# Moving two result additions behind the input statistics and a gating product in a Flamingo-style kernel

## The chip, the cores and the metric

The kernel runs on one core of one Trainium2 chip. The metric is the time of the whole program on the device in microseconds (us). In the profile PE is TensorE, PEld its weight load, DVE VectorE, ACT ScalarE, POOL GpSimd and SP SyncE, which here only issues DMAs.

## The reference, cut to what matters

The input x has shape (16, 128, 256), the context c the same. The result is two residual blocks, one behind the other:

```
x = x + tanh(g_xattn) * hyena(layernorm(x), k, bias, c, c)
x = x + tanh(g_ffn)   * ffn(layernorm(x), gate_w, up_w, down_w, scales)

hyena: per head group of 8 rows: kv[i,j] = v[i] * c[j]
       y = causal convolution of kv with k along the 256 positions, plus bias * kv
       out[j] = sum over i of y[i,j] * c[i]
ffn:   hidden = silu(x gate_w^T * gate_s) * (x up_w^T * up_s)   (704 wide)
       out    = hidden down_w^T * down_s
```

## The kernel before, in words

The 16 x 128 rows of x are laid out as 16 tiles of 128 rows by 256 columns (a tile is one head group h of all batches). A tile passes through two stages.

**First block.** DVE takes the statistics of the input row (`statistics1`: bn_stats, bn_aggr, two column operations, the last of which raises `moments1_ready`), POOL raises variance plus epsilon to the power -1/2 (`inverse_std1`), ACT centers and scales (`center1`, `normalize1`), and v and c are split into a high and a low part for the fast matmul format (`v_high` on ACT, `v_low` on POOL, the same for c). SP copies the parts into stacked operands (`stack_c`, `stack_v`). PE computes score products in three waves (`scores(h, w)`) into four PSUM banks; DVE multiplies three of the banks with a Toeplitz tile of k (`mask_most`, L866), while ACT copies the fourth out (`take_quarter`, L588) and POOL multiplies that one (`mask_quarter`, L415). PE then sums over the inner rows (`mix`, L1106). The bias term is summed by PE in `sum_skip` (L1133) and multiplied by DVE in `skip_product` (L881). `residual1` (L892) forms the new x, in a buffer `x1` of five tiles.

**Second block.** It works on pairs of tiles. DVE takes the statistics of x (`statistics2`, L813 to L820), POOL the power (`inverse_std2`, L371), ACT centers and scales, PE transposes. Six units (`unit(pair, u)`, L1054 to L1056) compute gate and up products, alternating between two banks, `unit_ps[0]` and `unit_ps[1]`. ACT applies silu to the gate half (L623), and DVE multiplies the up half by it (`times_up(pair, u)`, L907), which raises `h_ready` and frees the bank. Unit u, for u of 2 and more, waits for `h_ready` of unit u - 2. ACT and POOL split the hidden tile in a high and a low part (`h_high` L641, `h_low` L421), PE computes `down`, DVE scales it from PSUM to `res` (`scale_result`, L917) and adds x (`residual2`, L921: both inputs in SBUF, 128 x 256), which raises `res_ready`, for which `store` on SP waits.

**Order.** A step k works on `scores(k, ..)`, `mix(k - 1, ..)` and one part of a pair. Even steps hold units 4 and 5 and most of `down` of pair b = k - 4; odd steps hold units 0 to 3 of pair a = k - 3 and, at r = k - 5, the end of an earlier pair: last part of `down`, scaling, the two additions and the two stores. Each engine's instructions are written out by hand in program order; engines meet only at semaphores. `upcoming(k)` is tile k + 2, whose first normalization is done in step k. On DVE an odd step ends with `mask_most(k, 2)`, `times_up(a, 0)`, `skip_product(k)`, the two `residual2`, `times_up(a, 1)`, `statistics1`, `statistics2`, and `times_up(b, 2)` of the same pair opens the even step, followed by `mask_most(k + 1, 0)`.

On POOL an odd step ends with `h_low(a, 0)`, `inverse_std1`, `h_low(a, 1)`, `v_low`, `inverse_std2`, `add_skip`, then `mask_quarter(k + 1, 0)`. On ACT it ends with `silu(a, 0)`, `h_high(a, 0)`, `silu(a, 1)`, `center1`, `h_high(a, 1)`, `silu(a, 2)`, `normalize1`, `v_high`. On SP a step is `store(r)`, `stack_c(k + 2)`, `stack_v(k + 2)`, `load(k + 5)`.

Of the kernel before, what the change touches and what calls it, by code (L numbers as in the profile page):

```python
# [59 lines left out]
def units(pair, done):  # L60

    return pair // 2 * NU + done


def has_split_down(pair):

    return pair is not None and pair > 0
# [17 lines left out]
def is_tile(h):  # L85
    return 0 <= h < H


def first_half(k):

    return k - 3 if k % 2 == 1 and 0 <= k - 3 < H else None


def second_half(k):

    return k - 4 if k % 2 == 0 and 0 <= k - 4 < H else None


def remainder(k):

    return k - 5 if k % 2 == 1 and 0 <= k - 5 < H else None
# [12 lines left out]
def flamingo(nc, packed, scalars, gate_up_w, down_w, down_s, out):  # L114
# [8 lines left out]
    with ExitStack() as ctx:  # L123
# [91 lines left out]
        def x_row(h):  # L215
            return ins[:, h % SLOTS, 0:L]

        def c_row(h):
            return ins[:, h % SLOTS, L:2 * L]
# [8 lines left out]
        def upcoming(k):  # L228

            return k + 2 if k > 0 else H  # L230
# [4 lines left out]
        def xc_lap(h):  # L235
            return 16 * (h // SLOTS + 1)
# [551 lines left out]
        def _(dve):  # L788
# [3 lines left out]
            def statistics1(h):  # L792
                if not is_tile(h):
                    return
                if h == 0:
                    dve.wait_ge(first_x_loaded, 16)
                else:
                    dve.wait_ge(xc_loaded[h % SLOTS], xc_lap(h))
                nc.vector.bn_stats(stats[:, 0, :], x_row(h)).then_inc(stats1_done, 1)
                dve.wait_ge(stats1_done, h + 1)  # L800
                nc.vector.bn_aggr(mv[:, 0, :], stats[:, 0, :]).then_inc(aggr1_done, 1)
                if h >= 2:
                    dve.wait_ge(v_ready, h - 1)
                dve.wait_ge(aggr1_done, h + 1)
                nc.vector.tensor_scalar(neg_mean[:, h % 2, 0:1], mv[:, 0, 0:1], -1.0, None, ALU.mult)
                nc.vector.tensor_scalar(var_eps[:, h % 2, 0:1], mv[:, 0, 1:2], EPS, None, ALU.add  # L806
                                        ).then_inc(moments1_ready, 1)
# [51 lines left out]
            def mask_most(h, w):  # L859
                if not is_tile(h):  # L860
                    return
                dve.wait_ge(g_done, waves(h, w))
                if w == 0:
                    dve.wait_ge(rest_loaded[h % SLOTS], rest_lap(h))
                n = (RG - 1) * BANK // (L if w < 2 else P)
                nc.vector.tensor_tensor(by_batch(A[:, a_slot(h, w), 0:RG - 1, :].rearrange("p r n -> p (r n)"), w),  # L866
                                        by_batch(g_ps[:, 0:RG - 1, :].rearrange("p r n -> p (r n)"), w),
                                        T(h, w).unsqueeze(1).broadcast_to([P, n, (RG - 1) * BANK // n]), ALU.mult
                                        ).then_inc(most_masked, 1)

            def skip_product(h):
                if not is_tile(h):
                    return
                dve.wait_ge(skip_done, h + 1)
                if h >= 1:
                    dve.wait_ge(mix_done, h)
                if h >= 2:
                    dve.wait_ge(xs_ready, h - 1)
                if h == 0:
                    dve.wait_ge(tanh_ready, 1)  # L880
                nc.vector.scalar_tensor_tensor(out=skip[:, h % 2, :], in0=out_ps[:, L:2 * L], scalar=tanh_g[:, 0:1],  # L881
                                               in1=c_row(h), op0=ALU.mult, op1=ALU.mult).then_inc(skip_ready, 1)

            def residual1(h):
                if not is_tile(h):
                    return
                dve.wait_ge(mix_done, h + 1)
                dve.wait_ge(skip_done, min(h + 2, H))
                dve.wait_ge(xs_ready, h + 1)
                if h >= XSLOTS:  # L890
                    dve.wait_ge(res_ready, h - XSLOTS + 1)
                nc.vector.scalar_tensor_tensor(out=x1[:, h % XSLOTS, :], in0=out_ps[:, 0:L], scalar=tanh_g[:, 0:1],  # L892
                                               in1=xs[:, h % 2, :], op0=ALU.mult, op1=ALU.add).then_inc(x1_ready, 1)

            def xT_low(h):
                if not is_tile(h):
                    return
                dve.wait_ge(xT_hi_ready, h + 1)
                sl = slice((h % 2) * P, (h % 2 + 1) * P)
                nc.vector.tensor_tensor(xT_lo[:, h // 2 % 2, :, sl], turn_ps[:, 0:L].rearrange("p (c n) -> p c n", c=KC),  # L900
                                        xT_hi[:, h // 2 % 2, :, sl].bitcast(F32), ALU.subtract).then_inc(xT_lo_ready, 1)

            def times_up(pair, u):
                lo = P - REST if u == FULL else 0
                at = 0 if u == FULL else TOK
                dve.wait_ge(silu_ready, units(pair, u + 1))
                nc.vector.scalar_tensor_tensor(out=h_all[lo:P, u, :], in0=unit_ps[lo:P, u % 2, at:at + TOK],  # L907
                                               scalar=scal[lo:P, US + u:US + u + 1], in1=gate[lo:P, u % 2, :],
                                               op0=ALU.mult, op1=ALU.mult).then_inc(h_ready, 1)
# [9 lines left out]
            def residual2(pair, s):  # L919
                dve.wait_ge(res_scaled, pair + s + 1)  # L920
                nc.vector.tensor_tensor(res[:, s, :], res[:, s, :], x1[:, (pair + s) % XSLOTS, :], ALU.add  # L921
                                        ).then_inc(res_ready, 1)

            def rest_low(pair):

                dve.wait_ge(h_hi_ready, units(pair - 2, NU))
                lo = P - REST
                nc.vector.tensor_tensor(h_hi[0:REST, FULL, :], h_all[lo:P, FULL, :], h_hi[lo:P, FULL, :].bitcast(F32),
                                        ALU.subtract).then_inc(rest_low_ready, 1)

            def gate_up_low(n):
                dve.wait_ge(wgu_hi_ready, n + 1)
                if n > 0:
                    dve.wait_ge(wgu_lo_ready, n)
                sl = PORTIONS[n]
                nc.vector.tensor_tensor(wgu_lo[:, :, sl], wgu[:, :, sl], wgu_hi[:, :, sl].bitcast(F32), ALU.subtract
                                        ).then_inc(wgu_lo_ready, 1)
# [68 lines left out]
            for k in range(EARLY + 1, LAST + 1):  # L1006
                a, b, r = first_half(k), second_half(k), remainder(k)
                if b is not None:
                    times_up(b, 2)
                    mask_most(k, 0)  # L1010
                    times_up(b, 3)
                    if k == 4:
                        gate_up_low(4)
                    mask_most(k, 1)
                    residual1(k - 1)
                    skip_product(k)
                    xT_low(k - 2)
                    if k == H:
                        statistics2(H - 1)
                    times_up(b, 4)  # L1020
                    statistics1(upcoming(k))
                    times_up(b, 5)
                    mask_most(k, 2)
                    if has_split_down(b):
                        rest_low(b)
                    if k != H:
                        statistics2(k - 1)
                else:
                    mask_most(k, 0)
                    if k == H + 1:  # L1030
                        xT_low(H - 1)
                    if r is not None:
                        scale_result(r, 0)
                        scale_result(r, 1)
                    mask_most(k, 1)
                    if k != H + 1:
                        xT_low(k - 2)
                    residual1(k - 1)
                    mask_most(k, 2)
                    if a is not None:  # L1040
                        times_up(a, 0)
                    skip_product(k)
                    if r is not None:
                        residual2(r, 0)
                        residual2(r, 1)
                    if a is not None:
                        times_up(a, 1)
                    statistics1(upcoming(k))
                    statistics2(k - 1)

        @block.tensor
# [273 lines left out]
```

## Time and profile before

| what | value |
|---|---|
| median of 3 runs | 220.18 us (220.18 to 221.53) |
| the profiled execution, whole | 219.66 us |
| its span, first to last instruction | 217.9 us |
| PE busy | 206.9 us, 95% of the span |
| DVE busy | 175.3 us, 80% |
| POOL busy | 155.7 us, 71% |
| ACT busy | 131.9 us, 61% |
| granted TensorE clock | 1.0 of full speed in the mean, 9 tenths or more in every slice |
| DMA | mean 119 GB/s |

The profile is of one execution; 1.76 us of its 219.66 us lie outside the span. Matmul ends are modelled, so two matmul rows can overlap, and an idle time that is given for PE counts from the modelled end of the work before it. The chain of work that ended last is, by engine, PE 45%, POOL 20%, DVE 14%, issue 8%, ACT 8%.

### The profile page before, as it was taken

The numbers are of one execution on the slowest core, as the hardware profiler recorded it, in microseconds if no ns is written. First come the engines' busy times: TensorE is split into PE (matmuls) and PEld (weight loads), VectorE is DVE, ScalarE is ACT, GpSimd is POOL, SyncE is SP. The second block draws the span as 40 slices with busy tenths as digits, with TensorE's granted clock in tenths as the row PEclk, the third lists the DMA queues.
The fourth block names the chain that finished last, engine by engine and source line by source line (L and its number), as shares of the span: only waits on it lengthen the run. The fifth ranks groups of instructions, "written<-read, shape, count | busy, mean of one in ns | idle before, by whom it ended". The sixth has DMA issues, their size and how long they took to land.

```text
span 217.9 us, 6575 instructions
## 1 busy us (share of the span) xinstructions
PE 206.9 (95%) x2488; PEld 167.7 (77%) x2488; DVE 175.3 (80%) x336; ACT 131.9 (61%) x296; POOL 155.7 (71%) x190
## 2 busy tenths in 40 slices
PE   7999899999999999999999999999999999999993
PEld 7876586968687795968787796869787796988982
DVE  7888999999778888987988888987888778943432
ACT  3886567787555866388545866397546735445450
POOL 7796997789695978679694978579694956452230
PEclk9999999999999999999999999999999999999999
DMA  5889982187232525054233525051203200000001
GB/s 137 272 281 344 311 263 67 49 276 255 77 101 102 188 75 167 26 168 156 93 102 117 172 77 169 27 174 49 75 27 120 75 2 3 33 19 0 27 25 48
DMA packets 22294, 25.86 MB, mean 119 GB/s; under 512 B 2680, under 2 KB 18168, under 8 KB 22136
## 3 DMA queue, kind: packets, MB, share of 16 engines
q1 hardware_dynamic: 21408, 24.78, 34.8%
q10 hardware_dynamic: 856, 0.66, 0.9%
q8 instruction: 20, 0.33, 0.6%
q14 instruction: 10, 0.08, 0.1%
HBM read 10.76 MB, written 2.10 MB: 59 GB/s over the span
## 4 chain that ended last, share of the span: by engine, by line
PE 45%; POOL 20%; DVE 14%; issue 8%; ACT 8%; DMA 2%; SPq 1%; ACTq 0%; DVEq 0%; POOLq 0%
PE out_ps L1106 11%; PE g_ps L1084 7%; POOL A L415 7%; POOL h_lo L421 6%; PE unit_ps L1054 6%; PE unit_ps L1056 5%; PE unit_ps L1055 5%; DVE res L921 3%; PE out_ps L1133 3%; PE unit_ps L1191 3%; ACT gate L623 2%; DVE A L854 2%; POOL rstd L371 2%; DVE skip L881 2%; DVE h L907 2%
## 5 line engine op out<-in xcount | busy, mean ns | idle before, releaser
L866 DVE TENSOR_TENSOR A<-g_ps,ins 128x1536 f32<-128x1536 f32 x39 | 68.5, 1755 | 8.3 <-PE g_ps L1084 7.6
L415 POOL TENSOR_TENSOR A<-Gs,ins 128x512 f32<-128x512 f32 x48 | 61.7, 1285 | 8.2 <-ACT Gs L588 8.1
L1054 PE MATMUL unit_ps<-xT_hi,wgu_hi 128*128 128x256 f32 x176 | 52.0, 296 | 1.6 <-DVE h L907 1.6
L1055 PE MATMUL unit_ps<-xT_lo,wgu_hi 128*128 128x256 f32 x176 | 49.3, 280 | 0.0
L1056 PE MATMUL unit_ps<-xT_hi,wgu_lo 128*128 128x256 f32 x176 | 49.3, 280 | 0.0
L1106 PE MATMUL out_ps<-A,cT_wide 128*32 128x128 f32 (+1 forms) x1024 | 48.0, 329 | 0.0
L421 POOL TENSOR_TENSOR h_lo<-h,h_hi 128x256 fp32r<-128x256 f32 x35 | 26.1, 747 | 19.1 <-ACT h_hi L641 19.0
L588 ACT ACTIVATE Gs<-g_ps 128x512 f32<-128x512 f32 x48 | 28.3, 589 | 18.6 <-PE g_ps L1084 17.4
L1106 PEld LDWEIGHTS out_ps<-A,cT_wide 128*32 128x32 f32 x1024 | 28.1, 109 | 14.6 <-issue 2.7
L907 DVE SCALAR_TENSOR_TENSOR h<-unit_ps,scal,gate 128x256 f32<-128x256 f32 (+1 forms) x48 | 23.1, 481 | 17.6 <-ACT gate L623 17.5
L1054 PEld LDWEIGHTS unit_ps<-xT_hi,wgu_hi 128*128 128x128 f32 x176 | 33.1, 188 | 4.0 <-DVE h L907 2.8
L623 ACT ACTIVATE gate<-unit_ps,scal 128x256 f32<-128x256 f32 (+1 forms) x48 | 22.5, 469 | 18.3 <-PE unit_ps L1056 18.1
L1055 PEld LDWEIGHTS unit_ps<-xT_lo,wgu_hi 128*128 128x128 f32 x176 | 33.2, 188 | 0.0
L1056 PEld LDWEIGHTS unit_ps<-xT_hi,wgu_lo 128*128 128x128 f32 x176 | 33.1, 188 | 0.0
L1084 PE MATMUL g_ps<-c_stk,v_stk 32*128 32x128 f32 (+1 forms) x512 | 29.7, 305 | 3.2 <-DVE A L866 0.9
L1084 PEld LDWEIGHTS g_ps<-c_stk,v_stk 32*128 32x128 f32 x512 | 20.4, 184 | 15.0 <-issue 6.1
L641 ACT ACTIVATE h_hi<-h 128x256 fp32r<-128x256 f32 (+1 forms) x42 | 17.3, 411 | 7.7 <-DVE h L907 7.6
L364 POOL TENSOR_TENSOR rstd<-var_eps,minus_half 128x1 f32<-128x1 f32 x16 | 9.5, 592 | 11.7 <-DVE var_eps L806 11.7
L389 POOL TENSOR_TENSOR v_sp<-v,v_sp 128x256 fp32r<-128x256 f32 x14 | 10.3, 736 | 9.4 <-ACT v_sp L544 9.4
L1199 PE MATMUL unit_ps<-ident 128*128 128x128 f32 x96 | 15.1, 315 | 1.6 <-POOL ident L351 1.6
L1199 PEld LDWEIGHTS unit_ps<-ident 128*128 128x128 f32 x96 | 13.5, 222 | 2.2 <-POOL ident L351 1.6
L525 ACT ACTIVATE v<-ins,neg_mean 128x256 f32<-128x256 f32 x16 | 8.1, 506 | 11.1 <-DVE var_eps L806 11.0
(91 smaller groups left out, 371.7 us busy)
## 6 DMA issues: line engine op xcount, KB each, us to landing
ins<-packed SPq DMA_DIRECT2D x30, 256.0 KB, 3.6
c_stk<-c_sp SPq DMA_DIRECT2D x47, 128.0 KB, 2.6
v_stk<-v_sp SPq DMA_DIRECT2D x47, 128.0 KB, 2.1
out<-res SPq DMA_DIRECT2D x15, 128.0 KB, 2.1
wgu<-gate_up SPq DMA_DIRECT2D x1, 1408.0 KB, 7.1
wd<-down SPq DMA_DIRECT2D x1, 640.0 KB, 4.9
ins<-packed SPq DMA_DIRECT2D x2, 128.0 KB, 2.8
ins<-packed ACTq DMA_DIRECT2D x1, 256.0 KB, 4.1
```

Of the source, the lines that this page charges most:

```text
L415: nc.gpsimd.tensor_tensor(by_batch(A[:, a_slot(h, w), RG - 1, :], w), by_batch(Gs[:, w, :], w), T(h, w).unsqueeze(1).broadcast_to([P, n, B ...
L421: nc.gpsimd.tensor_tensor(h_lo[:, u, :], h_all[:, u, :], h_hi[:, u, :].bitcast(F32), ALU.subtract).then_inc(h_lo_ready, 1)
L588: nc.scalar.activation(Gs[:, w, :], g_ps[:, RG - 1, :], ACT.Copy).then_inc(quarter_out, 1)
L623: nc.scalar.activation(gate[lo:P, u % 2, :], unit_ps[0:rows, u % 2, 0:TOK], ACT.Silu, scale=scal[0:rows, GS + u:GS + u + 1]).then_inc(silu ...
L866: nc.vector.tensor_tensor(by_batch(A[:, a_slot(h, w), 0:RG - 1, :].rearrange("p r n -> p (r n)"), w), by_batch(g_ps[:, 0:RG - 1, :].rearra ...
L907: nc.vector.scalar_tensor_tensor(out=h_all[lo:P, u, :], in0=unit_ps[lo:P, u % 2, at:at + TOK], scalar=scal[lo:P, US + u:US + u + 1], in1=g ...
L1054: nc.tensor.matmul(dest, w_hi, a_hi, start=first, stop=False)
L1055: nc.tensor.matmul(dest, w_hi, a_lo, start=False, stop=False)
L1056: return nc.tensor.matmul(dest, w_lo, a_hi, start=False, stop=last)
L1084: last = nc.tensor.matmul(g_ps[:, rg, n * width:(n + 1) * width], v_stk[rows, h % DEEP, bq, m], c_stk[rows, h % DEEP, bq, l], start=True, ...
L1106: done = nc.tensor.matmul(out_ps[rg * QUAD:(rg + 1) * QUAD, mb * P:L], w_at, A[:, a_slot(h, w), rg, n * width:(n + 1) * width], start=((mb ...
L1199: nc.tensor.matmul(unit_ps[:, 1, 0:P], ident[:, :], ident[:, :], start=True, stop=True)
```

## The change

On DVE, in every odd step from 5 on, the order behind `skip_product(k)` becomes `statistics1(upcoming(k))`, `times_up(a, 1)`, then the two `residual2`, then `statistics2(k - 1)`. No instruction is added or removed, no wait is changed, and the other engines' programs are the same.

```diff
@@ -1040,12 +1040,12 @@
                     if a is not None:
                         times_up(a, 0)
                     skip_product(k)
+                    statistics1(upcoming(k))
+                    if a is not None:
+                        times_up(a, 1)
                     if r is not None:
                         residual2(r, 0)
                         residual2(r, 1)
-                    if a is not None:
-                        times_up(a, 1)
-                    statistics1(upcoming(k))
                     statistics2(k - 1)
```

`residual2` is there in all odd steps from 5 to 19, `times_up(a, 1)` in those from 5 to 17, `statistics1` in those from 5 to 13, and `statistics2` in those from 5 to 15.

## Rows read from the trace of the kernel before

**Rows 1.** Busy time by stretch, one period of two steps: us, then each engine's busy time.

```profile
90.20:114.60 24.40, 23.77 (x302) 18.97 (x302) 20.81 (x40) 15.59 (x36) 18.86 (x23) 1.00 0.37 120
```

**Rows 2.** Waits of the whole span, PE's on other engines: us in total, times, longest.

```profile
PE unit_ps L1054 <- DVE h L907: 1.6, 6, 0.3
...
PE g_ps L1084 <- DVE A L866: 0.9, 5, 0.2
...
PE g_ps L1084 <- ACT Gs L588: 0.8, 4, 0.2
```

**Rows 3.** Timeline of PE, 87 to 110 us: start, us, line, names, idle before.

```profile
91.79 0.28 PE L1056 MATMUL unit_ps<-xT_hi,wgu_lo 128*128 128x256 f32 x1
92.34 0.39 PE L1054 MATMUL unit_ps<-xT_hi,wgu_hi 128*128 128x256 f32 x1 [0.27 <-DVE h L907]
...
95.03 1.50 PE L1106 MATMUL out_ps<-A,cT_wide 128*32 128x256 f32 x24
96.70 0.51 PE L1084 MATMUL g_ps<-c_stk,v_stk 32*128 32x256 f32 x8 [0.16 <-DVE A L866]
...
106.81 1.50 PE L1106 MATMUL out_ps<-A,cT_wide 128*32 128x256 f32 x24
108.24 0.44 PE L1119 MATMUL turn_ps<-ident,xn 128*128 128x128 f32 x2
108.88 0.51 PE L1084 MATMUL g_ps<-c_stk,v_stk 32*128 32x256 f32 x8 [0.20 <-ACT Gs L588]
```

**Rows 4.** Timeline of DVE in the same stretch.

```profile
90.60 1.29 DVE L921 TENSOR_TENSOR res<-res,x 128x256 f32<-128x256 f32 x2
91.81 0.47 DVE L907 SCALAR_TENSOR_TENSOR h<-unit_ps,scal,gate 128x256 f32<-128x256 f32 x1
92.21 0.41 DVE L799 BATCH_NORM_STATS2 stats<-ins 128x6 f32<-128x256 f32 x1
...
93.07 0.42 DVE L813 BATCH_NORM_STATS2 stats<-x 128x6 f32<-128x256 f32 x1
...
94.40 0.48 DVE L907 SCALAR_TENSOR_TENSOR h<-unit_ps,scal,gate 128x256 f32<-128x256 f32 x1 [0.37 <-ACT gate L623]
94.80 1.75 DVE L866 TENSOR_TENSOR A<-g_ps,ins 128x1536 f32<-128x1536 f32 x1
...
101.37 0.42 DVE L799 BATCH_NORM_STATS2 stats<-ins 128x6 f32<-128x256 f32 x1
...
104.81 0.42 DVE L928 TENSOR_TENSOR h_hi<-h,h_hi 64x256 fp32r<-64x256 f32 x1
```

**Rows 5.** Timeline of ACT in the same stretch.

```profile
90.70 0.47 ACT L623 ACTIVATE gate<-unit_ps,scal 128x256 f32<-128x256 f32 x1
...
105.07 0.51 ACT L535 ACTIVATE v<-v,rstd 128x256 f32<-128x256 f32 x1 [1.63 <-POOL rstd L364]
...
108.25 0.57 ACT L588 ACTIVATE Gs<-g_ps 128x512 f32<-128x512 f32 x1
```

**Rows 6.** Timeline of POOL in the same stretch.

```profile
90.82 0.79 POOL L421 TENSOR_TENSOR h_lo<-h,h_hi 128x256 fp32r<-128x256 f32 x1 [1.14 <-ACT h_hi L641]
...
101.08 0.75 POOL L421 TENSOR_TENSOR h_lo<-h,h_hi 128x256 fp32r<-128x256 f32 x1
...
104.42 0.56 POOL L364 TENSOR_TENSOR rstd<-var_eps,minus_half 128x1 f32<-128x1 f32 x1
```

**Rows 7.** Line 921, 90.5 to 92 us: ns min/median/max, first and last start.

```profile
L921 DVE TENSOR_TENSOR res<-res,x x2: 415/688/961, 90.6 to 90.9; 128x256 f32<-128x256 f32 x2
```

**Rows 8.** Timelines of ACT and PE at step 15.

```profile
188.04 0.48 ACT L623 ACTIVATE gate<-unit_ps,scal 128x256 f32<-128x256 f32 x1
...
189.68 0.39 PE L1054 MATMUL unit_ps<-xT_hi,wgu_hi 128*128 128x256 f32 x1 [0.27 <-DVE h L907]
```

**Rows 9.** Busy time of POOL's long run, columns as in rows 1.

```profile
96.00:105.00 9.00, 8.83 (x122) 7.50 (x114) 7.47 (x14) 6.48 (x16) 8.97 (x12) 1.00 0.46 149
```

**Rows 10.** Timeline of SP's queue, 80 to 112 us.

```profile
92.58 1.85 SPq L284 DMA_DIRECT2D c_stk<-c_sp  x3
```

## The prediction

> **What bounds the kernel now.** I read the busy times first, then the busy times by stretch, then the list of waits, then the timelines of the four engines through one period. The engines repeat the same pattern every two steps. In the period from 90.20 to 114.60 us PE is busy 23.77 of 24.40 us, DVE 20.81 and POOL 18.86 [rows 1]. So PE is nearly the bound, and all that another order on DVE can give is the time in which PE stands still. The list of waits names three such places, and their counts say in which steps they occur: unit 3 waits for `times_up(a, 1)` 6 times, 1.6 us in all; a score wave waits for `mask_most` 5 times, 0.9 us; and one waits for the copy of the fourth bank 4 times, 0.8 us [rows 2]. The reader is to see in the timeline of PE where these sit: 92.34, 96.70 and 108.88 us [rows 3]. The times given there count from modelled ends, and unit matmuls that are listed with 0.28 us can follow each other by about 0.12 us, so the real loss at a wait is up to 0.16 us larger than its idle time.
>
> **The moved work in step 7, one by one.** Now: the additions start at 90.60, `times_up(a, 1)` at 91.81, the input statistics at 92.21, the statistics of x at 93.07 [rows 4]. So the additions take 1.21 us of DVE's order, `times_up` 0.40 and the input statistics 0.86. In the new order the input statistics start at 90.60 and `times_up(a, 1)` at 90.60 + 0.86 = 91.46, 0.35 us earlier. Its silu is done at 90.70 + 0.47 = 91.17 [rows 5], so it is not held up. The additions start at 91.86. The input moments are ready 92.21 - 90.60 = 1.61 us earlier.
>
> Does either get dearer where it now lands? The input statistics would run beside POOL's `h_low(a, 0)`, at 90.82 to 91.61. In the even step the same instruction runs at 101.37 inside POOL's row at 101.08 to 101.83 and takes 0.42 us, as elsewhere [rows 4, 6]: no charge. The additions, however, do pay today. One takes 415 ns and the other 961 [rows 7]; the second starts at 90.93 when POOL's `h_low` already runs, and ends at 91.89, 0.28 us behind the end of that one. It looks as if a DVE instruction with two SBUF inputs stands behind a POOL one that began first. That is 0.55 us of DVE time in each of six steps. In the new order the additions start at 91.86 and 92.19. POOL then runs `inverse_std1` (about 91.62 to 92.17), and `h_low(a, 1)` from about 92.48, since ACT must first center (0.5 us from 91.58) and split (0.4 us). DVE's second addition would end at 92.61 and has begun 0.3 us before POOL. The nearest row for an addition beside the power on a single column is `rest_low` at 104.81, two SBUF inputs, beside POOL's row at 104.42 to 104.98: 0.42 us, no charge [rows 4, 6]. I take 0.75 us for the pair, with the bounds 0.75 and 1.62 (the second is worked out under rival 2).
>
> The Trainium skill, SBUF — State Buffer, section "SBUF: two separate sides", says that DVE and GpSimd share a pair of SBUF ports as an exclusive lock: whichever instruction starts first holds it for its whole length, and a DVE instruction with two SBUF inputs counts, against any GpSimd instruction that reads SBUF. The 961 ns agree; the 0.42 us of `rest_low` beside the power do not.
>
> **The sum along PE.** (A) Unit 3 starts at 92.34, when its product ends at 92.28. Its predecessor on PE began at 91.79 and allows the next at about 91.91 [rows 3], so PE can take all of the 0.35 us: unit 3 at 91.99. That holds in steps 5, 7, 9, 11 and 13. In step 15 there are no input statistics, so `times_up(a, 1)` could move by the whole 1.21 us, but its silu ends only at 188.52, so the product at 189.0. PE starts unit 3 at 189.68 now [rows 8], and could, as in step 7, start it 92.34 - 91.91 = 0.43 us earlier: 0.43 us. In step 17 the additions don't precede anything that is late. A = 5 x 0.35 + 0.43 = 2.18 us.
>
> (B) Next late would be `mask_most(k + 1, 0)`, 94.80 to 96.55, for which the second score wave waits [rows 3, 4]. DVE stood 0.37 us for the silu of unit 2 ahead of `times_up(b, 2)` at 94.40. That silu was late because ACT, in program order, was still behind the centering that waits for the input moments. With those 1.61 us earlier the silu can run at about 92.3 (unit 2 is finished by then), DVE is through with the statistics of x at 91.86 + 0.75 + 0.9 = 93.5, and the mask starts as soon as its first score wave is there, 0.55 us behind the wave's start, 94.17 instead of 94.80. It ends at 95.93, and PE is through with its mix 0.35 us earlier than now, at 96.1. So the whole wait goes. It is 0.16 us by its row, and 0.24 by starts: mix at 95.03, next at 96.70, where the same mix at 106.81 is followed after 1.43 us [rows 3]. B = 5 x 0.24 = 1.20 us.
>
> (C) The third wait stands at the end of POOL's long run. From 96 to 105 us POOL is busy without a pause [rows 9], and ACT waits 1.63 us for its power at 105.07; behind that come the split of v, POOL's low part, the second power, the second normalization, and only then the copy of the fourth bank at 108.25 [rows 5]. POOL enters that run about 1.6 us earlier, because both `inverse_std1` and `h_low(a, 1)` do. It will then wait for PE and ACT here and there, so I reckon with 1.1 to 1.3 us at the power, and about 1.2 at the copy (107.05), where PE by then asks for it 0.6 to 0.7 us earlier than now. So this wait goes as well, with some 0.1 us to spare, which is thin. It is worth 0.20 us by its row, 0.28 with the 0.08 that B showed between idle time and starts. It occurs four times. C = 4 x 0.28 = 1.12 us.
>
> Sum: 2.18 + 1.20 + 1.12 = 4.50 us. The profiled execution took 219.66 us, so it would take 215.16. The median of the runs lies 0.52 us above it: 215.7 us. PE would then be busy nearly throughout, and nothing is left for it to wait on in the steady part.
>
> **Costed at nothing.** The stores leave later: the additions end at 92.28 and 92.61 instead of 91.02 and 91.89. Behind `store` on SP stand `stack_c` of tile k + 2 (now at 92.58 [rows 10]), `stack_v` and the load. The c stack then starts at about 93.9 and takes 1.85 us to issue, the v stack at 95.8 instead of 95.3, and the load 0.5 us later. The stacks are used by the first wave of step k + 2, shortly ahead of the mix at 106.81 [rows 3], so more than 5 us cover them. `res_ready` is also awaited by `residual1` of the next step, 6 us later, and by nobody sooner. The last additions (step 19) don't move.
>
> **Rivals.** (1) Only A is kept: B and C are given back, because another engine is late at the same place, for instance ACT's order around the copies. Then 220.18 - 2.2 = 218.0; with one of the two, 216.8. For it speaks the thin 0.1 us in C.
>
> (2) A DVE addition is held up by every POOL instruction that began first, the power on one column too. By the rows: the first addition, due at 91.86, waits for the end of POOL's power at 92.17 and ends 0.28 later, at 92.45; the second stands behind `h_low(a, 1)` to about 93.2 and ends at 93.48. The pair lasts 1.62 us, the statistics of x end at 94.4, `times_up(b, 2)` starts at 94.35 and the mask at 94.75, 0.05 earlier than now. So A and B vanish (0.05 left), and C stays, 4 x 0.28, as does step 15's 0.43: 1.8 us, 218.4. In the form in which only the second addition is caught, DVE is 0.5 us later than forecast and the mask starts at 94.4: 0.2 us of each B go, 216.7. Against the strict form speaks `rest_low`, 0.42 us beside the same power. The strict form is what the lock rule of the Trainium skill (SBUF — State Buffer, "SBUF: two separate sides") gives here, since the power reads SBUF.
>
> (3) Slower: DVE piles up. The pair of additions now stands directly ahead of the statistics of x, `times_up(b, 2)` and `mask_most(k + 1, 0)`. From 1.6 us for the pair on, the mask starts later than today, and all above that is added on PE's path. If POOL's instructions followed each other so that both additions stood behind a long one (0.79 us each, as now one does), the pair would take 2 x 0.96 = 1.92 us and more, 0.3 to 0.4 us over the point, 5 x 0.35 = 1.8 us: 222.0. Against it speaks that POOL has only one long instruction, `h_low(a, 1)`, in that stretch.
>
> (4) The waits are not PE's real limit, and it merely runs closer: within 1% of 220.18.
>
> **Chances.** Forecast with A, B and C (214.5 to 216.5) 0.60. Rival 1 (216.5 to 218.3) 0.14, the milder form of 2 (about the same times) 0.10. The strict form of 2 (218.3 to 219) 0.07, rival 4 0.05. Rival 3, 0.04. The low end of the range is A at its largest, 6 x 0.43, B 1.20 and C with the full 0.36: 5.2 us, 215.0, and 0.5 us for what goes in places that I did not count, 214.5. The high end takes in rival 1: 218.2. A measurement of this kernel tells about 1% from no change, so 218.0 is the line between faster and the same. Of rival 1 and the milder rival 2 most lies below it. Faster 0.80, the same 0.16, slower 0.04.
>
> **What the profile after would show.** Unit 3 starting about 0.2 us behind its predecessor's last matmul rather than 0.55, with no wait for L907 (A). No wait of L1084 for L866 or L588, and a period of 23.4 to 23.6 us instead of 24.40 (B, C). Line 921 at 415 ns for both additions (0.75 a pair). Input moments 1.6 us earlier against the skip product, and ACT's wait of 1.63 us at L535 shorter. Wrong would make it: a line 921 near 960 ns twice, a wait of the masks for DVE, or a score wave that waits for the stacks.

## The result, and the profile after

| | before | changed |
|---|---|---|
| median | 220.18 us (4 runs, 219.93 to 221.53) | 214.53 us (4 runs, 214.21 to 215.82) |
| ratio | | 0.9742, 95% interval 0.9686 to 0.9798 |
| a repeat at another time | 220.42 us | 214.28 us, ratio 0.9706, 0.9669 to 0.9742 |

The change makes the kernel 2.6% faster, 5.65 us against the 4.5 that were forecast. The low edge of the forecast range was 214.5 us. The median lies 0.03 us above it, the time by the ratio (220.18 x 0.9742 = 214.50) on it, and the repeat 0.2 us below it. Some executions of a kernel run some per cent longer at a lower granted clock; the ratios, the repeat and all medians below leave them out.

The profiled execution of the changed kernel took 215.82 us. In its early part (20 to 40 us) the granted TensorE clock was 0.91 in the mean, where the profile of before and the repeat have 1.00: it was 0.66 from 25 to 30 us, a mean of the two levels 1.00 (2.4 GHz) and 0.50 (1.2 GHz), and 1.00 around it. The skip product of step 5 comes at 67.59 us in it and at 66.19 in the repeat, against 65.82 before. From there on the two profiles of the changed kernel are alike, so differences below are taken between steps and not from the start of the span.

Busy time of two periods of the changed kernel, columns as in [rows 1]:

```profile
90.90:114.30 23.40, 23.40 (x303) 18.94 (x302) 20.27 (x41) 15.97 (x36) 18.96 (x23) 1.00 0.38 125
114.30:137.60 23.30, 23.30 (x302) 18.84 (x301) 20.17 (x41) 15.97 (x36) 18.96 (x23) 1.00 0.38 126
```

The period went from 24.39 us (skip product at 90.20, then 114.61, 139.00, 163.42) to 23.33 (114.26 to 137.59), and PE is busy by its records in all of it. The prediction expected 23.4 to 23.6 us. The three waits of [rows 2] are gone from the list.

The PE rows that answer to [rows 3]. The table behind them sets the distances of starts of the two kernels side by side:

```profile
115.85 0.28 PE L1056 MATMUL unit_ps<-xT_hi,wgu_lo 128*128 128x256 f32 x1
116.06 0.39 PE L1054 MATMUL unit_ps<-xT_hi,wgu_hi 128*128 128x256 f32 x1
...
118.72 1.50 PE L1106 MATMUL out_ps<-A,cT_wide 128*32 128x256 f32 x24
120.16 0.51 PE L1084 MATMUL g_ps<-c_stk,v_stk 32*128 32x256 f32 x8
...
125.11 0.29 PE L1056 MATMUL unit_ps<-xT_hi,wgu_lo 128*128 128x256 f32 x1
125.23 0.28 PE L1054 MATMUL unit_ps<-wd_hi,h_hi 128*128 128x256 f32 x1
...
131.47 0.44 PE L1119 MATMUL turn_ps<-ident,xn 128*128 128x128 f32 x2
131.86 0.51 PE L1084 MATMUL g_ps<-c_stk,v_stk 32*128 32x256 f32 x8
```

| place | before, us between starts | changed | gain |
|---|---|---|---|
| A, last of unit 2 to unit 3 | 0.55 (91.79 to 92.34) | 0.21 | 0.34 |
| B, mix to second score wave | 1.67 (95.03 to 96.70) | 1.44 | 0.23 |
| C, transpose to score wave | 0.64 (108.24 to 108.88) | 0.39 | 0.25 |
| D, last of unit 5 to `down` | 0.29 | 0.12 | 0.17 |

D was not in the prediction. It stood in the timeline of PE of the kernel before, without a mark of a wait:

```profile
101.64 0.28 PE L1056 MATMUL unit_ps<-xT_hi,wgu_lo 128*128 128x256 f32 x1
101.93 0.36 PE L1054 MATMUL unit_ps<-wd_hi,h_hi 128*128 128x256 f32 x1
```

`down(b, 0)` waits for `h_low(b, 3)`, which POOL ended at 101.83 [rows 6]. Modelled matmul ends (101.64 + 0.28 = 101.92) cover the wait, so the list of waits has no entry for it. Between the start of unit 5 and that of the next score wave there are 4.75 us before (100.94 to 105.69) and 4.51 after (124.41 to 128.92), so the whole of D is 0.24: the second matmul behind the wait is late too, 0.20 us behind the first (101.93 to 102.13) where it is now 0.12 (125.23 to 125.35). Measured in the same way, over a stretch of starts, A is 0.36 and C 0.24 (in the neighbouring period), and A + B + C + D = 0.36 + 0.23 + 0.24 + 0.24 = 1.07 us. The period shrank by 1.06.

DVE in the changed kernel, step 9, which answers to [rows 4]:

```profile
114.26 0.47 DVE L881 SCALAR_TENSOR_TENSOR skip<-out_ps,tanh_g,ins 128x256 f32<-128x256 f32 x1
114.65 0.42 DVE L799 BATCH_NORM_STATS2 stats<-ins 128x6 f32<-128x256 f32 x1
...
115.53 0.48 DVE L907 SCALAR_TENSOR_TENSOR h<-unit_ps,scal,gate 128x256 f32<-128x256 f32 x1
115.92 0.75 DVE L921 TENSOR_TENSOR res<-res,x 128x256 f32<-128x256 f32 x2
116.58 0.42 DVE L813 BATCH_NORM_STATS2 stats<-x 128x6 f32<-128x256 f32 x1
...
117.46 0.48 DVE L907 SCALAR_TENSOR_TENSOR h<-unit_ps,scal,gate 128x256 f32<-128x256 f32 x1
118.22 1.76 DVE L866 TENSOR_TENSOR A<-g_ps,ins 128x1536 f32<-128x1536 f32 x1 [0.29 <-PE g_ps L1084]
```

The input statistics start 0.39 us behind the skip product instead of 2.01, the product of unit 1 1.27 instead of 1.61. The additions take 0.75 us the pair, and `times_up(b, 2)` no longer waits for its silu; what waits is the mask, for PE. POOL and ACT beside it, which answer to [rows 5, 6]:

```profile
114.88 0.74 POOL L421 TENSOR_TENSOR h_lo<-h,h_hi 128x256 fp32r<-128x256 f32 x1 [1.15 <-ACT h_hi L641]
115.69 0.55 POOL L364 TENSOR_TENSOR rstd<-var_eps,minus_half 128x1 f32<-128x1 f32 x1
116.54 0.75 POOL L421 TENSOR_TENSOR h_lo<-h,h_hi 128x256 fp32r<-128x256 f32 x1 [0.30 <-ACT h_hi L641]
...
123.74 0.74 POOL L421 TENSOR_TENSOR h_lo<-h,h_hi 128x256 fp32r<-128x256 f32 x1
```

```profile
127.80 0.51 ACT L535 ACTIVATE v<-v,rstd 128x256 f32<-128x256 f32 x1 [0.89 <-POOL rstd L364]
...
131.23 0.58 ACT L588 ACTIVATE Gs<-g_ps 128x512 f32<-128x512 f32 x1
```

`h_low(b, 3)` is through at 124.48, 0.75 us ahead of the `down` that needs it; before it was through 0.1 us ahead. The copy of the fourth bank ends at 131.81, 0.05 us ahead of the score wave. Line 921 of the whole changed run, which answers to [rows 7]:

```profile
L921 DVE TENSOR_TENSOR res<-res,x x16: 415/416/421, 69.2 to 211.0; 128x256 f32<-128x256 f32 x16
```

From step to step: 163.42 - 65.82 = 97.60 us from step 5 to 13 before, 160.93 - 67.59 = 93.34 after (4.26 less); step 13 to 15 24.12 and 23.30 (0.82 less); step 15 to the last scaling 26.60 and 26.07 (0.53 less). Together 5.61 us, the difference of the medians being 5.65.

### The profile page after: what moved, and what is told of

Its sections match the earlier page's. It is cut to its first block, busy times and chain, and to the rows that moved or that the text cites. A ratio compares the mean times of both kernels' runs of the same rounds, so it can differ in the third digit from the quotient of the medians.

```text
span 214.0 us, 6575 instructions
## 1 busy us (share of the span) xinstructions
PE 205.6 (96%) x2488; PEld 167.1 (78%) x2488; DVE 171.8 (80%) x336; ACT 133.7 (62%) x296; POOL 156.1 (73%) x190
## 4 chain that ended last, share of the span: by engine, by line
PE 87%; DVE 4%; DMA 2%; ACT 2%; issue 2%; POOL 1%; SPq 1%; ACTq 0%; DVEq 0%
PE out_ps L1106 21%; PE unit_ps L1054 14%; PE unit_ps L1055 12%; PE unit_ps L1056 12%; PE g_ps L1084 12%; PE out_ps L1133 5%; PE turn_ps L1119 3%; PE unit_ps L1191 3%; DVE A L854 2%; PE unit_ps L1199 1%; DMA ins<-packed 1%; DMA v_stk<-v_sp 1%; PE unit_ps L1184 1%; PE g_ps L1054 1%; PE g_ps L1056 1%
## 5 line engine op out<-in xcount | busy, mean ns | idle before, releaser
L1106 PE MATMUL out_ps<-A,cT_wide 128*32 128x128 f32 (+1 forms) x1024 | 49.3, 335 | 0.0
L1199 PE MATMUL unit_ps<-ident 128*128 128x128 f32 x96 | 14.5, 306 | 1.6 <-POOL ident L351 1.6
L1199 PEld LDWEIGHTS unit_ps<-ident 128*128 128x128 f32 x96 | 12.9, 213 | 2.2 <-POOL ident L351 1.6
L1055 PE MATMUL unit_ps<-wd_lo,h_hi 128*128 128x256 f32 x50 | 14.1, 282 | 0.0
L1056 PE MATMUL unit_ps<-wd_hi,h_lo 128*128 128x256 f32 x50 | 14.1, 282 | 0.0
```

Source lines behind the costliest of these rows:

```text
L1055: nc.tensor.matmul(dest, w_hi, a_lo, start=False, stop=False)
L1056: return nc.tensor.matmul(dest, w_lo, a_hi, start=False, stop=last)
L1106: done = nc.tensor.matmul(out_ps[rg * QUAD:(rg + 1) * QUAD, mb * P:L], w_at, A[:, a_slot(h, w), rg, n * width:(n + 1) * width], start=((mb ...
L1199: nc.tensor.matmul(unit_ps[:, 1, 0:P], ident[:, :], ident[:, :], start=True, stop=True)
```

## The experiments

Each kernel has the order of DVE, or of POOL, edited in one place. The diffs are against the kernel before where nothing else is said. The theory that they test: in the kernel before, a loop from the input moments over POOL's long run, ACT's copy and PE back to DVE sets the period, so that waits of PE that lie inside it have no price of their own; once the moments are early enough, PE's own work sets it, and then each wait left on PE has its price.

**Product first, additions and statistics behind it.**

```diff
                     skip_product(k)
+                    if a is not None:
+                        times_up(a, 1)
                     if r is not None:
                         residual2(r, 0)
                         residual2(r, 1)
-                    if a is not None:
-                        times_up(a, 1)
                     statistics1(upcoming(k))
```

> Order behind the skip product: times_up(a,1), both additions, statistics1, statistics2. The input statistics stay where they were, only the product of unit 1 goes ahead. Theory (a loop through the input moments, POOL's run and the copy of the fourth bank sets the period; the wait for times_up(a,1) is a wait inside it): the product starts at its silu's end, 0.6 us earlier, but the input moments come at the same time to within 0.05 us, so the period stays 24.3 to 24.45 us, what A gives reappears as a longer wait for mask_most or for the copy, and only step 15 gains 0.4 to 0.5: 219.5 to 220.2 us. Rival (each wait has its own price): A alone, 6 x 0.36 = 2.2 us, 218.0.

Measured: 219.81 us against 220.50, ratio 0.9971 (0.9936 to 1.0006). Its waits of PE, 60 to 200 us, and two steps of DVE:

```profile
PE g_ps L1084 <- DVE A L866: 3.9, 5, 0.8
PE g_ps L1084 <- ACT Gs L588: 0.9, 4, 0.2
```

```profile
115.87 0.47 DVE L881 SCALAR_TENSOR_TENSOR skip<-out_ps,tanh_g,ins 128x256 f32<-128x256 f32 x1
116.89 0.48 DVE L907 SCALAR_TENSOR_TENSOR h<-unit_ps,scal,gate 128x256 f32<-128x256 f32 x1 [0.55 <-ACT gate L623]
117.30 0.75 DVE L921 TENSOR_TENSOR res<-res,x 128x256 f32<-128x256 f32 x2
117.96 0.42 DVE L799 BATCH_NORM_STATS2 stats<-ins 128x6 f32<-128x256 f32 x1
...
140.39 0.47 DVE L881 SCALAR_TENSOR_TENSOR skip<-out_ps,tanh_g,ins 128x256 f32<-128x256 f32 x1
```

The wait of unit 3 is gone, and the wait for the mask grew from 0.9 to 3.9 us in the same five steps. The period is 24.52 us, 0.13 longer; 0.08 of that is the later start of the input statistics behind the skip product, the rest isn't accounted for. The rival that prices A alone at 2.2 us falls. The additions are at 415 ns here too, so the vanished collision gives nothing as long as it doesn't bring the input statistics forward.

**Input statistics first, the product last.**

```diff
                     skip_product(k)
+                    statistics1(upcoming(k))
                     if r is not None:
                         residual2(r, 0)
                         residual2(r, 1)
                     if a is not None:
                         times_up(a, 1)
-                    statistics1(upcoming(k))
```

> Order: statistics1, both additions, times_up(a,1), statistics2. Input moments 1.6 us earlier, but the product of unit 1 about 0.35 us later than in the kernel before (0.86 for the statistics, and the first addition, due at 91.46 on the clock of the kernel before, stands behind POOL's h_low(a,0) to 91.6). Theory (loop opened, then PE is the bound and pays only its remaining wait): PE's own time 23.33 plus a wait at unit 3 of 0.36 + 0.35 = 0.7, period 24.0 us, total 218 to 219. Rival (all of the gain comes through the input moments, unit 3's wait is slack): as the changed kernel, 214.5 to 215.

Measured: 217.91 us, ratio 0.9868 (0.9809 to 0.9926). The period is 24.02 (113.89 to 137.91). The one wait of its steady part:

```profile
PE unit_ps L1054 <- DVE h L907: 3.2, 6, 0.6
```

The product starts 1.93 us behind the skip product, 0.66 later than in the changed kernel, and the period is 0.69 longer: with the loop open, A has its full price. The collision that was expected for the first addition cost nothing: the pair took 0.75 us, as the addition began (115.15) only 0.09 us before POOL's `h_low(a, 0)` ended.

**Additions last.**

```diff
+                    statistics2(k - 1)
                     if r is not None:
                         residual2(r, 0)
                         residual2(r, 1)
-                    statistics2(k - 1)
```

> Order: statistics1, times_up(a,1), statistics2, both additions. Theory (in the changed kernel PE has no wait left in the steady part): nothing to gain, 214.2 to 214.8 us, period 23.33. It could lose if the additions meet h_low(a,1) on POOL and push times_up(b,2) and the mask: then line 921 shows about 960 ns and the period is 23.4 to 23.6. Rival (DVE's order still bounds it): 0.3 us per period less, 213.

This diff and the next are against the changed kernel. Measured: 214.96 us, 214.18 at the fastest, ratio 0.9718 (0.9642 to 0.9795); the period is 23.35. The pair of additions took 1.10 us here, partly beside `h_low(a, 1)`, and nothing came of it: the list has no wait of PE in the steady part.

**One addition ahead of the statistics.**

```diff
                     skip_product(k)
+                    if r is not None:
+                        residual2(r, 0)
                     statistics1(upcoming(k))
                     if a is not None:
                         times_up(a, 1)
                     if r is not None:
-                        residual2(r, 0)
                         residual2(r, 1)
```

> Order: first addition, statistics1, times_up(a,1), second addition, statistics2. The product of unit 1 is back where it was in the kernel before (0.33 + 0.86 = 1.19 us behind the skip product's successor, against 1.21), the input moments are still 1.28 us earlier. Theory (PE bound once the loop is open, with the wait at unit 3 left): period 23.33 + 0.36 = 23.7, total 216.2 to 216.7. Rival (the input moments carry everything): 214.5. Rival (the vanished collision of the additions with POOL carries it): line 921 at 415 ns here too, 214.5 as well.

Measured: 216.35 us, ratio 0.9812 (0.9733 to 0.9892), the period 23.69 (113.35 to 137.04). The wait of PE:

```profile
PE unit_ps L1055 <- DVE h L907: 1.3, 5, 0.3
```

Only A is back, with 0.36 us in the period, and B, C and D stay away with the moments 0.33 us later than in the changed kernel. Both additions took about 415 ns. Both rivals, that the moments or the vanished collision carry everything, fall.

**D removed alone, in the kernel before** (POOL, even steps):

```diff
-                mask_quarter(k, 1)
                 if has_split_down(b):
                     h_low(b, 3)
+                mask_quarter(k, 1)
```

> The kernel before, but on POOL in even steps h_low(b,3) stands ahead of mask_quarter(k,1). That takes away the wait at the start of down(b,0), 0.24 us by PE's starts, which the prediction didn't count (D). Loop theory: it is a wait inside the loop, so what D gives comes back as a longer wait for the copy of the fourth bank; period unchanged at 24.4, total 219.9 to 220.4. Rival (each wait has its own price): 5 x 0.24 = 1.2 us less, 219.0.

Measured: 219.65 us against 219.89, ratio 0.9983 (0.9949 to 1.0018). Its profiled execution took 226.55 us, as the granted clock was 0.66 from 10 to 15 us and 0.50, the level of 1.2 GHz, from 15 to 25. From 30 to 200 us it was 1.00, and only that part is read: the period there is 24.40 (121.62 to 146.02). Unit 5 to the next score wave takes 4.50 us, so D is gone. And the waits of PE, and the place C:

```profile
PE g_ps L1084 <- ACT Gs L588: 1.7, 4, 0.4
```

```profile
139.42 0.44 PE L1119 MATMUL turn_ps<-ident,xn 128*128 128x128 f32 x2
140.30 0.51 PE L1084 MATMUL g_ps<-c_stk,v_stk 32*128 32x256 f32 x8 [0.44 <-ACT Gs L588]
```

The distance at C is 0.88 instead of 0.64 us: it took over D's 0.24 to the hundredth.

**The collision removed alone, in the kernel before** (POOL, odd steps):

```diff
+                inverse_std1(upcoming(k))
                 if a is not None:
                     h_low(a, 0)
-                inverse_std1(upcoming(k))
```

> The kernel before, but on POOL in odd steps h_low(a,0) stands behind inverse_std1, so that POOL is idle while DVE adds. DVE's order is untouched. Expected: both additions at 415 ns, 0.75 us the pair, everything behind them on DVE 0.46 to 0.55 us earlier. Loop theory: POOL's long run begins about 0.5 us earlier (the moved h_low ends before v_low can start), the period is 23.9 us, total 217 to 217.8, which would be the part of the gain that the vanished collision gives. Rival (the collision costs DVE time off the path): 220.2.

Measured: 217.29 us, ratio 0.9886 (0.9868 to 0.9904). DVE in two steps:

```profile
113.59 0.47 DVE L881 SCALAR_TENSOR_TENSOR skip<-out_ps,tanh_g,ins 128x256 f32<-128x256 f32 x1
113.98 0.75 DVE L921 TENSOR_TENSOR res<-res,x 128x256 f32<-128x256 f32 x2
...
115.04 0.42 DVE L799 BATCH_NORM_STATS2 stats<-ins 128x6 f32<-128x256 f32 x1
...
137.45 0.48 DVE L881 SCALAR_TENSOR_TENSOR skip<-out_ps,tanh_g,ins 128x256 f32<-128x256 f32 x1
```

The pair takes 0.75 us instead of 1.29, the input statistics start 0.56 us sooner behind the skip product, and the period is 23.86 us, 0.53 shorter. So 2.6 us can be had without touching DVE, as long as the POOL instruction that held an addition up goes behind it.

**Two tries at what is left of A, in the changed kernel** (both diffs are against it). The expectations put it at 0.13 us per period. First, the skip product behind the product of unit 1:

```diff
-                    skip_product(k)
                     statistics1(upcoming(k))
                     if a is not None:
                         times_up(a, 1)
+                    skip_product(k)
```

> The changed kernel, with skip_product(k) moved behind statistics1 and times_up(a,1) in odd steps. In the changed kernel the 48 matmuls of units 0 to 3 with the next score wave take 6.02 us between starts, in the run with the product first 5.89: unit 3 still waits 0.13 us for the product, which starts 1.27 us behind the skip product, while its silu is done at 1.0. Here the product starts as soon as that silu ends. Theory (PE is the bound and this is its last wait in the steady part): period 23.33 - 0.13 = 23.2, five times, total 213.7 to 214.0 us. Rival (the skip product, 0.4 to 0.8 us later, holds up the skip sum or POOL's add_skip; or the DVE is now late for the mask): a new wait on PE and 214.5 or more.

Measured: 215.66 us, ratio 0.9794 (0.9746 to 0.9843), slower than the changed kernel beside it (214.28 us). DVE, then POOL, of one step, and the wait of PE:

```profile
114.52 0.47 DVE L881 SCALAR_TENSOR_TENSOR skip<-out_ps,tanh_g,ins 128x256 f32<-128x256 f32 x1
114.91 1.29 DVE L921 TENSOR_TENSOR res<-res,x 128x256 f32<-128x256 f32 x2
...
117.00 0.47 DVE L907 SCALAR_TENSOR_TENSOR h<-unit_ps,scal,gate 128x256 f32<-128x256 f32 x1
117.39 1.75 DVE L866 TENSOR_TENSOR A<-g_ps,ins 128x1536 f32<-128x1536 f32 x1
```

```profile
115.13 0.79 POOL L421 TENSOR_TENSOR h_lo<-h,h_hi 128x256 fp32r<-128x256 f32 x1 [0.16 <-ACT h_hi L641]
```

```profile
PE g_ps L1084 <- DVE A L866: 2.0, 5, 0.4
```

The second addition is due at 115.24, 0.11 us behind the start of `h_low(a, 1)`, and is held up: 1.29 us for the pair, a mask that starts with no wait because DVE itself is late, and a period of 23.62. This is the milder form of the prediction's second rival. It exists, but in this order and not in the changed kernel's.

Second, the product of unit 1 between bn_aggr and the two column operations of the input statistics (the definition of `statistics1`, split in two to match, isn't shown, and the comments are added here):

```diff
-                    statistics1(upcoming(k))
+                    statistics1(upcoming(k), True)   # bn_stats, bn_aggr
                     if a is not None:
                         times_up(a, 1)
+                    moments1(upcoming(k))            # the two column operations
```

> The changed kernel, with times_up(a,1) between bn_aggr and the two column operations of the input statistics. The product starts 0.15 us earlier, the input moments are ready 0.4 us later, 1.2 us ahead of the kernel before. Theory (the loop through the moments would allow 24.39 - 1.2 = 23.2, PE alone 23.2): period 23.2 to 23.25, total 213.7 to 214.2 us. If the loop is a little longer than that, a wait for mask_most or for the copy comes back and the period is 23.3 to 23.4, 214.5.

> The changed kernel once more, unedited, to stand beside these two on the same chip: 214.2 to 214.8 us, period 23.33.

Measured beside each other: 213.41 us for the split (213.16 to 215.21), ratio 0.9695 (0.9647 to 0.9743); 214.28 for the changed kernel (213.94 to 214.41), ratio 0.9706 (0.9669 to 0.9742). Two periods of the split:

```profile
65.00:88.20 23.20, 23.20 (x303) 18.87 (x302) 20.25 (x40) 15.74 (x36) 19.85 (x25) 1.00 0.39 126
88.20:111.30 23.10, 23.10 (x303) 18.77 (x302) 20.15 (x40) 15.74 (x36) 18.93 (x24) 1.00 0.38 127
```

By its PE starts the period is 23.13 us (third score waves at 109.30 and 132.43), against 23.33, so the split should be some 0.9 us faster. The medians differ by 0.87 us, but two of the five executions of the split are slower than all of the changed kernel, and the intervals of the ratios overlap: the shorter period is shown, the shorter time isn't.

What was left of A was 0.20 us per period, not 0.13. In the changed kernel unit 3 follows unit 2 after 0.21 us and its second matmul comes 0.22 behind the first (116.06 to 116.28); in the split both distances are 0.12 us, which is the whole difference of the periods. Like D, this wait stands in no list. The changed kernel's PE was therefore not yet through with its waits.

Seven kernels in one table. Starts are counted from that of the skip product in the same odd step:

| kernel | input statistics | product of unit 1 | period |
|---|---|---|---|
| before | 2.01 | 1.61 | 24.39 |
| product first | 2.09 | 1.02 | 24.52 |
| collision removed alone | 1.45 | 1.06 | 23.86 |
| one addition ahead | 0.73 | 1.60 | 23.69 |
| statistics first | 0.39 | 1.93 | 24.02 |
| changed | 0.39 | 1.27 | 23.33 |
| additions last | 0.39 | 1.26 | 23.35 |

The first three follow the first column closely (0.08 later, 0.13 longer; 0.56 sooner, 0.53 shorter) and take no notice of the second. The last four follow the second (0.33 later, 0.36 longer; 0.66 later, 0.69 longer) and not the first.

The links of the loop can be followed in the trace of the kernel before. ACT centers when the input moments come; POOL starts on the low part of v behind ACT and is not idle again until its power ends at 104.98; ACT waits for that power [rows 5]; its copy ends at 108.82 and the score wave starts at 108.88 [rows 3, 5]; PE comes to unit 0 at 111.98, and DVE, after waiting for the silu of that unit, to the next skip product at 114.61:

```profile
93.19 0.51 ACT L525 ACTIVATE v<-ins,neg_mean 128x256 f32<-128x256 f32 x1 [2.01 <-DVE var_eps L806]
95.29 0.74 POOL L389 TENSOR_TENSOR v_sp<-v,v_sp 128x256 fp32r<-128x256 f32 x1 [0.48 <-ACT v_sp L544]
...
114.21 0.48 DVE L907 SCALAR_TENSOR_TENSOR h<-unit_ps,scal,gate 128x256 f32<-128x256 f32 x1 [0.35 <-ACT gate L623]
```

In the changed kernel POOL waits inside that run, so the run no longer hangs on the moments alone:

```profile
121.79 0.74 POOL L398 TENSOR_TENSOR vbc<-vb,ins 128x256 f32<-128x256 f32 x1 [0.16 <-ACT vb L560]
```

The links are read from the traces. What the runs show is that the period follows the start of the loop, and that a wait taken out inside it comes back at another place.

## Why the prediction missed its range

- **What bounds the kernel now.** The step that failed. "The list of waits names three such places", and the sum was made of these three. A fourth, D, 0.24 us in each of five periods, 1.2 us in all, was not in the list, since modelled matmul ends covered it. `h_low(b, 3)` lay in [rows 6], and ended 0.1 us ahead of the `down` that waits for it. The warning that starts tell more than idle times was in the text, but was applied only where a wait was already named. That term is the difference: 4.50 + 1.2 = 5.7 us, against 5.61 step by step. The busy times hid it too, as they rest on modelled ends: 24.40 - 23.77 = 0.63 us a period, where 1.06 were gained.
- **A, B and C.** A was forecast at 2.18 us, and is 5 x 0.36 + 0.53 = 2.33. B was forecast at 5 x 0.24 and is 0.23 each. C was forecast at 4 x 0.28 and is 0.24 or 0.25 each. Each of these sizes holds to 0.2 us, and their sum to 0.1. Their independence does not hold. The prediction gave each wait a price and added, and made rival 1 of A alone, 218.0 us. The runs show that A alone is worth nothing in steps 5 to 13 (24.52 us), and D alone nothing (24.40). B, C and D come with the earlier moments, and A counts only behind them. The sum was of the right kind because this change opens the loop wide enough; it would have been wrong for half of the change. Nor is it so that "nothing is left for it to wait on": 0.20 us of A stayed in each period, which only the split showed.
- **The moved work.** Statistics 0.86 to 0.88 us and not dearer beside POOL, the product 0.35 us sooner (0.34 against the skip product), the moments 1.61 sooner (1.62), the silu in time: all as worked out. The 0.55 us collision is gone in all six steps, with both additions at 415 ns. The first began at 115.92, inside the power on one column (115.69 to 116.24), and was not held up, which speaks against the strict form of rival 2. The second started ahead of `h_low(a, 1)` at 116.54. The lock rule of the Trainium skill (SBUF — State Buffer, "SBUF: two separate sides") would have let that power hold the first addition up; the measurement decides, and here it did not.
- **C's thin margin** of "some 0.1 us" is 0.05 in the profile, and it held. Counted from the skip product, ACT's instruction behind the power came 1.33 us sooner (14.87 to 13.54), where 1.1 to 1.3 were reckoned with, and the copy 1.08 (18.05 to 16.97) instead of 1.2, while PE came to its transposes 0.83 sooner (18.04 to 17.21) instead of 0.6 to 0.7.
- **Costed at nothing.** SP's c stacks went out at 94.33 and the v stacks at 96.80 behind the stores of step 7. No score wave from 60 us on waited for them.
- **Step 15.** 0.43 was forecast and 0.53 measured to the end. The product is bound by its silu there (185.23, behind 0.53 us of waiting), as forecast. The other 0.1 is the second matmul of unit 3: it stood 0.23 us behind the first (189.68 to 189.91), and unit 3's matmuls are now 0.12 us apart from the first on.
- **The range.** Its low end allowed 0.5 us "for what goes in places that I did not count", and the uncounted place was 1.2. With D in the sum the forecast would have been about 214.5 us.

Rivals 1, 3 and 4 did not occur in the changed kernel.

## What to carry to other kernels

Before pricing waits one by one in a periodic kernel, subtract: the period minus the bottleneck engine's own work, taken from starts and from the same sequence of instructions where it runs unhindered, bounds what any reordering can give, also for waits that no list shows. Then ask which loop of engines sets the period. A wait inside that loop was worth nothing alone (two runs, 0.9971 and 0.9983, both intervals including 1), while moving the instruction that starts the loop moved the period by the same amount until the bottleneck engine was full. When instructions are reordered, see what runs beside them on the engine that can hold them up: here 0.55 us per addition hung on which of two started 0.1 to 0.3 us earlier.

## What the runs showed of the hardware

A DVE addition of two SBUF tensors (128 x 256, float32) takes 415 ns when no POOL instruction holds it up. When a POOL instruction on 128 x 256 tensors has begun first, the addition ends 0.28 us behind that one, unless its own 415 ns take longer: 961 to 968 ns with POOL 0.11 to 0.12 us ahead, 767 with POOL 0.25 us ahead (additions last, 116.61 against 116.36). If the addition begins first it takes 415 ns, and the POOL instruction at most 0.06 us more (0.79 to 0.80 instead of 0.74).

A POOL power on one column (0.55 us) that began 0.23 us ahead left the addition at 415 ns. The other way round there is a trace of an effect: in the run with the statistics first the power began 0.16 us behind the additions (115.31 against 115.15) and took 0.66 us. bn_stats, with one SBUF input, takes 0.42 us beside a POOL instruction on full tensors.

The chip can also grant PE less for a stretch: 0.66 from 25 to 30 us in one execution of the changed kernel, which was at step 5 1.4 us later than its repeat, and 0.50 (1.2 GHz) from 15 to 25 us in the one with D removed. PE was busy 4.32 of the 5 us ahead of the first fall, and 4.33 in the repeat, where the clock stayed at 1.00, so the rows don't show what brought it about. The steady periods behind it, at 1.00, were not changed by it.
